# A new order for ScalarE's, VectorE's and GpSimd's side work in two attention layers that share one stream of heads

## The diff under test

ScalarE's copy of the sums ("keep") stands right behind the A piece in the order, before the next head's exponent; it stood one head later. Before VectorE evicts a piece that lies behind head `at`, it takes the maxima up to `at + 4` (odd) or `at + 5` (even); it took them up to `at + 3`. The pieces of L3's batches lie at other heads with other steps. In the last norm of batches 0 to 2 the step (x - mean) * rstd is done on GpSimd, in two parts behind set heads, and scale and offset follow two heads later than they did; the last batch keeps it on VectorE.

```diff
--- before.py
+++ after.py
@@ -1358,10 +1358,11 @@
     put(36, output_pieces(2, 1) + [('XT3', 1), ('Q', 3, 0, 0), ('Q', 3, 0, 1), ('SQ', 3, 0, 0), ('SQ', 3, 0, 1), ('V', 3, 0, 0)]
         + stack_pieces(3, 0, 2) + stack_pieces(3, 0, 3)[:1])
     put(51, output_pieces(2, 2) + [('XT3', 2)] + stack_pieces(3, 0, 3)[1:] + [p for g in range(4, 8) for p in stack_pieces(3, 0, g)])
-    put(67, output_pieces(2, 3) + [('XT3', 3), ('K', 3, 1, 0), ('Q', 3, 1, 0), ('Q', 3, 1, 1)]
+    put(66, output_pieces(2, 3) + [('XT3', 3), ('K', 3, 1, 0), ('Q', 3, 1, 0), ('Q', 3, 1, 1)]
         + [(kind, 3, 1, g) for kind in ('SK', 'SQ') for g in range(8)] + [('V', 3, 1, 0)] + output_pieces(3, 0), 2)
-    put(133, output_pieces(3, 1), 3)
-    put(165, output_pieces(3, 2) + output_pieces(3, 3)[:2], 3)
+    put(134, output_pieces(3, 1), 4)
+    put(162, output_pieces(3, 2), 2)
+    put(178, output_pieces(3, 3)[:2], 4)
     ending = output_pieces(3, 3)[2:]
 
     pe = [('F', p) for p in opening] + [('S', 0), ('S', 1)] + [('F', p) for p in second] + [('S', 2)]
@@ -1395,21 +1396,16 @@
         while maxima <= min(n, HEADS - 1):
             dve.append(('max', maxima))
             maxima += 1
-            for when, what in list(later):
-                if maxima > when:
-                    dve.append(what)
-                    later.remove((when, what))
-
-    later = []
     for kind, p in pe:
         if kind == 'S' and p == 2:
             act.append(('shift', 2))
         if kind == 'T':
             at = p
             act.append(('exp', p))
-        if kind == 'A' and p == QUADS - 1:
-            at = HEADS
+        if kind == 'A':
             act.append(('keep', p))
+            if p == QUADS - 1:
+                at = HEADS
         if kind == 'F':
             if p == ('V', 2, 0, 0):
                 act.append(('gate', 0))
@@ -1419,21 +1415,17 @@
                 if p == ('K', 2, 0, 1):
                     max_to(1)
                 elif at >= 0:
-                    max_to(at + LEAD)
+                    max_to(at + (4 if at % 2 else 5))
                 dve.append(('E', p))
                 if p == ('Q', 2, 0, 0):
                     dve += [('mask', 0), ('normalise', 1)]
                 if p[:2] == ('OP', 3):
                     dve.append(('moments', p[2]))
-                    if at < HEADS:
-                        later.append((at + 5, ('final', p[2])))
-                    else:
+                    if p[2] == B - 1:
                         dve.append(('final', p[2]))
         if at >= 0 and at < HEADS and (kind == 'T' and at not in behind or kind == 'F'):
             if at % 4 == 3 and at + 3 < HEADS:
                 act.append(('shift', at + 3))
-            if at % 4 == 2 and at > 4:
-                act.append(('keep', at // 4 - 1))
     return pe, act, dve, bank, earlier, behind
 
 
@@ -1526,6 +1518,11 @@
             eng.wait_ge(f_full, number[p] + 1)
 
         R = ROWS.index('L3_xattn_gamma')
+
+        def normed(eng, b, u):
+            j = 2 * b + u
+            eng.wait_ge(rstd_ok, b + 1)
+            eng.tensor_scalar(y[:, b % 2, u, :], chip.x[:, j, :], mv[:, j, 0:1], rstd[:, j:j + 1], ALU.subtract, ALU.mult).then_inc(y_ok, 1)
 
         def scale_norm(eng, b):
             eng.wait_ge(y_ok, 2 * b + 2)
@@ -1859,12 +1856,10 @@
                     dve.tensor_scalar(ve[:, 2 * b:2 * b + 2], mv[:, 2 * b:2 * b + 2, 1], 1e-6, None, ALU.add).then_inc(var_ok, 1)
 
                 def final(b):
-                    dve.wait_ge(rstd_ok, b + 1)
-                    for j in (2 * b, 2 * b + 1):
-                        dve.tensor_scalar(y[:, b % 2, j % 2, :], chip.x[:, j, :], mv[:, j, 0:1], rstd[:, j:j + 1], ALU.subtract, ALU.mult).then_inc(y_ok, 1)
-                    if b == B - 1:
-                        scale_norm(dve, b)
-                        offset_norm(dve, b)
+                    normed(dve, b, 0)
+                    normed(dve, b, 1)
+                    scale_norm(dve, b)
+                    offset_norm(dve, b)
 
                 for kind, what in dve_order:
                     if kind == 'E':
@@ -1954,9 +1949,12 @@
                             add_bias(b)
                         if b < B - 1 and i == position['OP', 3, b] + 5:
                             inverse_deviation(b)
-                        if b < B - 1 and i == position['OP', 3, b] + 9:
+                        for u in range(2):
+                            if b < B - 1 and i == position['OP', 3, b] + 7 + 2 * u:
+                                normed(pool, b, u)
+                        if b < B - 1 and i == position['OP', 3, b] + 11:
                             scale_norm(pool, b)
-                        if b < B - 1 and i == position['OP', 3, b] + 11:
+                        if b < B - 1 and i == position['OP', 3, b] + 13:
                             offset_norm(pool, b)
 
                 clear(spare[0][:, 0:768].bitcast(F32))
```

## The program it belongs to

```python
# L2: 16 heads of width 16; a = layer_norm(context)
Q, K, V = x @ Wq.T, a @ Wk.T, a @ Wv.T
attn = softmax(where(mask, Q @ K.T * 16**-0.5, -inf))      # 256 x 256 for each head
x = x + tanh(gate) * ((attn @ V) @ Wo.T)
# L3: 32 heads of width 8, 8 key/value heads
q, k, v = x @ Wq + bq, ctx @ Wk + bk, ctx @ Wv + bv
attn = softmax(q @ k.T / sqrt(8) + mask)
x = x + (attn @ v) @ Wo + bo
mu, var = mean(x), var(x)
out = (x - mu) * rsqrt(var + 1e-6) * gamma + beta
```

## Baseline

| | before |
|---|---|
| time, median of 3 (lowest to highest) | 1278.29 us (1277.89 to 1281.12) |
| profiled execution: its own time / its span | 1278.61 us / 1276.7 us |
| busy over the span: PE, DVE, ACT, POOL | 90%, 64%, 50%, 53% |
| 1000 to 1050 us: PE, DVE, ACT, POOL busy | 46.43, 27.69, 25.38, 27.05 us |
| 1217 to 1245 us: PE, DVE, ACT, POOL busy | 28.00, 18.76, 20.10, 20.03 us |
| 1170 to 1187, 1203 to 1217, 1245 to 1260 us: PE busy | 13.88, 10.96, 11.90 us |
| granted TensorE clock in those three | 1.00, 0.88, 0.77 |
| one GpSimd subtraction of the row maximum, 128 x 512 | 1.04 us |

### One profiled run, no edit

The page is one execution under the profiler, slowest core; times in us unless marked ns, Lnnn a source line. Parts: engine busy times, 40 slices in busy tenths (PEclk is TensorE's granted clock), DMA queues, the critical chain, the costliest instruction groups (busy, mean ns, idle before and its releaser), DMA issues. The chain is left out here.

```text
span 1276.7 us, 20661 instructions
## 1 busy us (share of the span) xinstructions
PE 1149.9 (90%) x7388; PEld 893.4 (70%) x7388; DVE 822.4 (64%) x2019; ACT 637.0 (50%) x1428; POOL 677.4 (53%) x736
## 2 busy tenths in 40 slices
PE   5999999999999999999999958987589999999895
PEld 4788888887878888888887843443456666667673
DVE  6776666677656766667666555796665545666664
ACT  3655655556645655565554212403135645686672
POOL 3665665567645665566575114473015554565673
PEclk9999999999999999999999979999699999999998
DMA  6210221022101211121101200000020100000000
GB/s 209 67 50 18 67 66 50 18 67 66 60 13 62 67 51 48 36 67 67 49 19 31 68 17 1 0 1 0 1 59 1 35 1 1 2 2 2 10 9 17
DMA packets 35110, 47.05 MB, mean 37 GB/s; under 512 B 3865, under 2 KB 22082, under 8 KB 35010
## 3 DMA queue, kind: packets, MB, share of 16 engines
q1 hardware_dynamic: 34640, 44.83, 11.0%
q10 hardware_dynamic: 370, 0.91, 0.2%
HBM read 44.69 MB, written 1.05 MB: 36 GB/s over the span
## 5 line engine op out<-in xcount | busy, mean ns | idle before, releaser
L444 POOL TENSOR_TENSOR a_prob<-a_prob,a_inv_total 128x512 f32<-128x512 f32 x128 | 144.3, 1128 | 208.0 <-DVE a_inv_total L732 208.0
L1969 POOL TENSOR_TENSOR scores<-scores,neg_max 128x512 f32<-128x512 f32 x144 | 147.8, 1043 | 131.0 <-DVE neg_max L1838 131.0
L637 ACT ACTIVATE a_prob<-psum,a_neg_max 128x257 f32<-128x257 f32 x256 | 119.2, 473 | 94.2 <-DVE a_neg_max L729 93.4
L1761 ACT ACTIVATE prob_T<-psum 128x512 f32<-128x512 f32 x192 | 112.0, 602 | 91.4 <-PE psum L1682 91.3
L1682 PE MATMUL psum<-ident,scores 128*128 128x128 f32 x768 | 114.0, 283 | 0.8 <-POOL scores L1969 0.7
L736 DVE TENSOR_TENSOR a_probT_lo<-psum,a_probT_hi 128x512 fp32r<-128x512 f32 x128 | 88.0, 688 | 32.7 <-ACT a_probT_hi L641 32.2
L1682 PEld LDWEIGHTS psum<-ident,scores 128*128 128x128 f32 x768 | 86.1, 143 | 32.4 <-issue 19.2
L1838 DVE CUSTOM_DVE_ANT_0 scores<-psum,ctx_rows 128x256 f32<-128x256 f32 x256 | 92.1, 419 | 18.5 <-PE psum L1669 18.5
L566 PE MATMUL psum<-ident,a_prob 128*128 128x128 f32 x512 | 77.8, 274 | 24.1 <-DVE a_probT_lo L736 21.5
L566 PEld LDWEIGHTS psum<-ident,a_prob 128*128 128x128 f32 x512 | 60.0, 140 | 44.6 <-issue 20.9
L729 DVE TENSOR_REDUCE a_neg_max<-psum 128x2 f32<-128x514 f32 x128 | 87.2, 681 | 1.2 <-PE psum L486 1.2
(11 more groups left out here) (346 smaller groups left out, 3343.9 us busy)
## 6 DMA issues: line engine op xcount, KB each, us to landing
wk_raw<-in_L_xattn_wk SPq DMA_DIRECT2D x16, 512.0 KB, 6.4
wq_raw<-in_L_xattn_wq SPq DMA_DIRECT2D x16, 512.0 KB, 5.7
wv_raw<-in_L_xattn_wv SPq DMA_DIRECT2D x16, 512.0 KB, 3.8
wo_raw<-in_L_xattn_wo SPq DMA_DIRECT2D x16, 512.0 KB, 4.0
ctx_rows<-in_ctx SPq DMA_DIRECT2D x3, 512.0 KB, 4.1
x_rows<-in_x SPq DMA_DIRECT2D x2, 512.0 KB, 9.7
ctx_rows<-in_mask_Bx1xSxS_ff SPq DMA_DIRECT2D x1, 1024.0 KB, 5.4
out_dram<-x_rows SPq DMA_DIRECT2D x4, 256.0 KB, 2.1
```

Source lines behind the costliest of these rows:

```text
L444: pool.tensor_tensor(prob[:, m % 4, :, 0:S], prob[:, m % 4, :, 0:S], rtot[:, m % 4, :].unsqueeze(2).to_broadcast([P, 2, S]), ALU.mult)
L637: act.activation(prob[:, m % 4, q, 0:S + 1], s_bank(g)[:, q, 0:S + 1], ACT.Exp, bias=negm[:, m % 4, q:q + 1], accum_out=tot[:, m % 4, q:q ...
L1761: act.activation(pT[:, i % PT, :], t_bank(i), ACT.Exp, scale=1.0 if on_scalar(i) else -1.0).then_inc(exp_ok, 1)
L1969: pool.tensor_tensor(sc[:, i % SC, :, :], sc[:, i % SC, :, :], m[:, i % SC, :].unsqueeze(2).to_broadcast([P, 2, S]), ALU.subtract).then_in ...
```

## Forecast, written ahead of the run

TensorE was taken to bound the stream, so only its interruptions could be saved: 6 + 13 - 4.5 is 14.5 us, taken as 13. Predicted 1265 us, between 1259 and 1272; faster 0.90, within 0.3% 0.07, slower 0.03.

## Timing with the edit

Change in run time: -1.6%.

| | before | after |
|---|---|---|
| time, median | 1278.15 us (1277.89 to 1281.12) | 1258.63 us (1257.27 to 1259.17) |
| ratio | | 0.984, 95% interval 0.9823 to 0.9857 |
| span of the profiled execution | 1276.7 us | 1257.0 us |

The kernel became faster by 19.5 us (1278.15 - 1258.63), 0.4 us beyond the fast end of the stated range.

The account below looks back on a forecast made before the run.

Parts of the forecast that it names:

- The copy: Layer 2 part: pieces wait for a PSUM bank whose sums ScalarE copies one head late; 6 of 8.5 us saved.
- The stall at layer 3's projections: Output projections of three layer 3 batches: late maxima and VectorE's rstd wait idle TensorE; nearly all of 13 us open.
- VectorE's 2.13 us wait for rstd: Layer 3's output projections: VectorE idles 2.13 us for GpSimd's rstd, making maxima late; the new order removes this wait.
- GpSimd's price: Layer 3's normalising steps on GpSimd: about 0.75 us each, leaving 1.5 us TensorE wait for each of three batches, 4.5 us.
- The clock: After layer 3's second and third projections the granted clock falls; sums groups take 1.94 against 1.07 us, about 4 us together.
- The tail: Behind the last head: about 13 us of serial steps, which keep their steps.
- The way to a slower kernel: Dense layer 2 part: later VectorE evictions hold PSUM banks, GpSimd's load holds turns; about 1284 us; slower given 0.03.

## Looking back

### Why the kernel became faster, and by more than forecast

**Main cause: two changes of order, one for each gap that interrupted TensorE.** They are ScalarE's copy of the sums right behind its piece, and VectorE's maxima taken further ahead before it blocks on a projection of layer 3. With these two alone, the step of the norm and the places of the pieces as before, the kernel took 1257.82 us, against 1258.63 for the whole change and 1278.15 before. The copy alone took 1269.44 us beside a kernel before of 1277.64: 8.2 us. The maxima order, added to that, gave the other 11.6 us (1269.44 - 1257.82), or 13.0 us if each of the two is taken against the kernel before that ran beside it (1277.64 and 1279.04). The other two parts add nothing to these. They are not idle without them: with the copy moved and the maxima late, they brought 2.9 us (1266.51 against 1269.44).

**The copy (right in mechanism, its size the first step that failed).** The forecast said that pieces of layer 2's part wait for a PSUM bank whose sums ScalarE copies one head late, took 6 of the 8.5 us of such waits as saved without a reason for leaving the rest, and counted nothing but the waits. With the copy alone 7.9 of the 8.5 us were gone and the time fell 8.2 us. In its profile the sums of heads 120 to 123, the last ahead of layer 3's first projection, start 10.0 us earlier (0.9 us of it is lost again behind them), and 10.0 us earlier with the whole change too. That is more than the waits: other waits of TensorE there grew by 1.4 us, so that its idle time fell by 6.6 us (10.2 to 3.6), and its busy time fell by 3.4 us for the same matmuls (197.1 to 193.7). Why the busy time fell is not shown; it is about 0.2 us for each of the 15 waits that went. ScalarE was busy only 68.9 of 125 us there, so that it had room for the earlier copy, and TensorE bounded the stretch. The Trainium skill, page "PSUM — Partial Sum Buffer", section "PSUM bank collisions raise a hardware error", tells to guard PSUM by bank and quadrant, or more simply by bank, and not by address. In this kernel a piece waits for the read of its whole bank, and the trace of the kernel with the copy put back shows the price, 0.55 us of TensorE and 0.78 us of weight load for one.

**The stall at layer 3's projections (right in place, the split between causes wrong).** The forecast blamed two things there: maxima not taken before VectorE blocks on the projection, and VectorE's 2.13 us wait for rstd. It put about 13 us (9.3 idle, about 4 in slow groups) as open; 11.6 us came, or 13.0 by the other count. But it came from the maxima. With them taken ahead only at the three projections, and nowhere else, the kernel kept its whole gain (1258.98 us). With VectorE still normalising, it kept it too (1257.37 us). Without them, and with the norm on GpSimd, it took 1266.51 us. The wait for rstd was a result of the late maxima: GpSimd works in order, and what it had to subtract ahead of rstd came late. In the kernel before it made two late subtractions first and came to rstd 4.70 us after the residual add began. In the kernel with the copy and the maxima order alone, where VectorE still does the step, it made none at the second projection and came after 1.98 us, and VectorE did not wait at all. At the first projection of that kernel, where only one head's maxima more were early and not two, it made one, came after 3.70 us, and VectorE still waited 1.84 us.

**GpSimd's price (the second step that failed).** The forecast took off 4.5 us for GpSimd's added work, "1.5 us of TensorE wait left for each of three batches". It had halved the duration of a 128 x 512 step (1491 ns) to 0.75 us; the 128 x 256 step with its two per-row operands took 1.23 us. So the work was larger than thought and its price smaller. TensorE did wait 3.2 us for GpSimd. But taking the step away from GpSimd again removed those waits and brought 1.4 us of waits for maxima instead, and the time did not change beyond its spread (1257.37 against 1258.63 us). As a part of the change against what it replaced, its price was about 1 us or nothing.

**The sum.** The forecast added 6 + 13 - 4.5 to 14.5 us and rounded down to 13; 19.5 us came. By place, in the profiles: 10.0 us came ahead of the first projection of layer 3, where 6 were forecast, and 9.6 us from there on, where 13 - 4.5 = 8.5 were. So the larger part of the miss is the copy's term. Behind that point TensorE's idle time fell by 6.1 us (10.2 to 4.1) and its busy time by 3.5 us (79.2 to 75.7), beside the 9.3 and 4 us that the forecast named as open there; what is missing of the idle time, 3.2 us, is as long as the waits for GpSimd.

**The clock.** In the stretches of 14 and 15 us around the second and third projection the granted clock stood at 0.88 and 0.77 before. TensorE had stood idle 2.09 and 2.63 us at one wait just before, and groups behind it took nearly double: eight matmuls of the turns 1.93 us, not 1.09, at the second, and the sums 1.94 us at the third. After, no wait for maxima or GpSimd exceeds 0.55 us, the clock is granted at 1.00 there and the sums take 1.07 us. The Trainium skill, page "TensorE: Matmul & The Clock Gate", section "What's actually happening", gives the clock two levels, 1.2 GHz when idle and 2.4 GHz when busy; the trace agrees, with 1.94 against 1.07 us. The length of one idle time alone did not decide it: at the first projection before, one of 1.83 us was not followed by a lower clock, but in the kernel with only the maxima order put back one of 1.51 us was, at the second projection: the granted clock was 0.50 from 1207 to 1209 us.

**The tail** kept its length, as forecast: from the start of the last sums to the end of the span, 14.4 us before (1276.7 - 1262.30) and after (1257.0 - 1242.62).

**The way to a slower kernel** that the forecast named, late evictions in the dense pieces of layer 2's part, did not come about. With the copy moved, the sums of heads 120 to 123 start at 1162.86 us with the maxima in the old order and at 1162.81 us in the new one.

**Open.** The parts do not add up alone. With the copy put back and all else new the kernel lost 13.4 us, not 8.2. The maxima order was worth 7.9 us beside the new places and the norm on GpSimd, and 11.6 us or more without them. The traces show more waits in the first case (TensorE idle 1.4 us between 1100 and 1165 us, where it is busy throughout otherwise); why they arise was not tried. The maxima order without the moved copy, and all else as before, was not run.

### What to carry to other kernels

In a list that an engine runs in order, what another engine waits for goes at the place where its input is ready, not one step later; when the waited-for engine has slack, count the whole wait as saved to begin with, and look for what grows in its place. Before an engine blocks on a long piece, let it do all the work that is already possible: at three places here that was worth some 8 to 13 us, and a second wait that looked like a cause of its own vanished with it. Price a move of work from one engine to another against the waits it takes away, not only for those that it adds.

### What the runs showed of the hardware

A GpSimd tensor-scalar step on 128 x 256 f32 with two operands of one value for each row took 1.23 us, and one on 128 x 512 with constants 1.49 us: half the elements, 0.82 of the time. (The two differ in their operands too.) VectorE did two of the former in 0.73 us. The tensor-tensor scale and offset of 128 x 512 took 1.29 us on GpSimd.
